# Routing weights expanded from 96 stacked bf16 rows in a three-part decoder layer

**Trace summary.** The page is one execution under the profiler, slowest core; times in us unless marked ns, Lnnn a source line. Parts: engine busy times, 40 slices in busy tenths (PEclk is TensorE's granted clock), DMA queues, the critical chain, the costliest instruction groups (busy, mean ns, idle before and its releaser), DMA issues. The chain is left out here.

```text
span 354.9 us, 7999 instructions
## 1 busy us (share of the span) xinstructions
PE 330.6 (93%) x2835; PEld 242.5 (68%) x2835; DVE 250.1 (70%) x839; ACT 191.6 (54%) x387; POOL 132.1 (37%) x214
## 2 busy tenths in 40 slices
PE   6789989999999999999999999999989999998993
PEld 6789866688756784876576958775655676643572
DVE  2842585248998735699998347899964868898636
ACT  4923835541358758342756874316789627456420
POOL 4382462325611432343554224432226635212301
PEclk9699999999999999999999999999999999899956
DMA  7945880376951016856620165763501063200001
GB/s 269 369 162 175 246 217 5 100 208 179 235 161 36 14 35 173 229 170 144 166 86 17 28 171 163 210 155 85 134 7 37 2 166 111 85 6 0 3 0 59
DMA packets 26360, 42.77 MB, mean 121 GB/s; under 512 B 7469, under 2 KB 18361, under 8 KB 24017
## 3 DMA queue, kind: packets, MB, share of 16 engines
q1 hardware_dynamic: 26009, 41.72, 42.0%
q10 hardware_dynamic: 312, 0.55, 0.4%
HBM read 29.48 MB, written 12.32 MB: 118 GB/s over the span
## 5 line engine op out<-in xcount | busy, mean ns | idle before, releaser
L752 ACT ACTIVATE pa<-bank_a 128x512 f32<-128x512 f32 x64 | 35.9, 601 | 15.0 <-PE bank_a L1206 13.4
L981 DVE CUSTOM_DVE_ANT_0 x<-bank_b,mraw 128x128 bf16<-128x128 f32 x192 | 42.2, 284 | 1.0 <-PE bank_b L1264 0.8
L890 DVE TENSOR_REDUCE nma<-bank_a 128x4 f32<-128x512 f32 x64 | 40.5, 681 | 1.6 <-PE bank_a L1189 1.2
L1095 PE MATMUL bank_a<-xH,wH 128*128 128x256 f32 x128 | 36.9, 289 | 0.6 <-DVE xL L871 0.6
L1096 PE MATMUL bank_a<-xL,wH 128*128 128x256 f32 x128 | 36.0, 281 | 0.0
L1097 PE MATMUL bank_a<-xH,wL 128*128 128x256 f32 x128 | 35.9, 281 | 0.0
L758 ACT ACTIVATE pb<-bank_b 128x512 f32<-128x512 f32 x54 | 30.0, 603 | 6.6 <-PE bank_b L1275 3.7
L881 DVE SCALAR_TENSOR_TENSOR qr<-bank_a,bqk,qkp 128x256 f32<-128x256 f32 x32 | 14.0, 478 | 24.7 <-ACT qkp L723 24.7
L628 POOL TENSOR_TENSOR qkp<-qr,qkp 128x512 bf16<-128x512 f32 x16 | 18.6, 1166 | 32.1 <-DVE qkp L886 32.1
L723 ACT ACTIVATE qkp<-bank_a,bqk 128x256 bf16<-128x256 f32 x32 | 13.4, 471 | 29.9 <-PE bank_a L1097 27.1
L743 ACT ACTIVATE bank_b<-mT 128x512 f32<-128x512 f32 x48 | 27.8, 608 | 2.4 <-DVE x2T L1051 1.1
(11 more groups left out here) (216 smaller groups left out, 825.3 us busy)
## 6 DMA issues: line engine op xcount, KB each, us to landing
scr_q<-qkp SPq DMA_DIRECT2D x8, 384.0 KB, 3.3
qs<-scr_q SPq DMA_DIRECT2D x8, 384.0 KB, 4.4
scr_k<-qkp SPq DMA_DIRECT2D x8, 384.0 KB, 2.9
ks<-scr_k SPq DMA_DIRECT2D x8, 384.0 KB, 4.7
scr_x<-xp SPq DMA_DIRECT2D x8, 384.0 KB, 2.7
qx<-scr_x SPq DMA_DIRECT2D x8, 384.0 KB, 4.0
wraw<-in_L_attn_attn_qkvw_dram SPq DMA_DIRECT2D x2, 1024.0 KB, 8.9
qs<-scr_q SPq DMA_DIRECT2D x8, 256.0 KB, 4.8
```

The costliest lines, as they stand in the source:

```text
L752: act.activation(pa[:, n % NP, :], pa_bank(i, *step)[:], ACT.Exp, scale=HD ** -0.5).then_inc(*ra.is_empty(i, *step))
L890: dve.tensor_reduce(nma[:, b, 4 * j:4 * j + 4], pa_bank(i, *step)[:].rearrange("p (m t) -> p m t", m=KT), AX.X, ALU.max, negate=True).then ...
L981: last = dve.tensor_tensor_reduce(unread[:, part * P:(part + 1) * P], pb_bank(i, *step)[:, r * P:(r + 1) * P], mraw[:], -1.0, -LOWEST, ALU ...
L1095: pe.matmul(dst, lh, rh, start=kt == 0, stop=False)
```

**Timings so far.**

| | before |
|---|---|
| runs (us) | 354.52, 354.98, 360.04; median 354.98 |
| span of the profiled execution (us) | 354.9 |
| TensorE products, busy (us) | 330.6 (93%) |
| VectorE, busy | 250.1 (70%) |
| ScalarE, busy | 191.6 (54%) |
| GpSimd, busy | 132.1 (37%) |
| granted clock, slices 1 to 38 of 40 | 0.9 of full speed, but 0.6 in slice 2 and 0.8 in slice 35 |
| granted clock, last two slices | 0.5 and 0.6 |

**Computes.**

```python
x = _layernorm(x + self_attention(x))              # x: 8 x 128 x 512, 32 heads of 16
x = _layernorm(x + cross_attention(x, ctx_1024))   # 8 kv heads, 128 x 128 mask
# the feed-forward part, E = 8 experts:
xf = x.reshape(-1, H)
routing = softmax(xf @ gate_w.T, axis=1)           # 1024 x 8
in_scale  = routing @ in_channel_scale             # 8 x 512
out_scale = routing @ out_channel_scale            # 8 x 512
out = xf * in_scale @ sign(weight).T * out_scale + bias
x = _layernorm(x + out)
```

**Modification.** The softmax weights of a sequence are split into three bf16 parts and laid out as six blocks of 16 columns (part 0, 0, 0, 1, 1, 2; eight columns of each are used, the rest are zeros). One bf16 transpose makes 96 rows of them. The scale tables are split once, and stacked to match (part 0, 1, 2, 0, 1, 0), so that one bf16 product over 96 rows adds the six part products. The weights are split by GpSimd in groups 0 to 2 and by VectorE in the last. Two steps, `cs` and `csd`, split the tables and stack them by DMA; GpSimd also clears two tiles at the start. `rc` has a buffer of its own now, and the waits for its sharing are gone. ORDER has the two new steps and is the same otherwise; UNREAD is the same.

```diff
+PITCH = 16
+RR = 6 * PITCH
-    C0.rows B0.ldc:0 A1.ldq:0 A0.pv:1,5 A0.pv:1,6 A1.ldq:1 A0.pv:1,7 B0.xt:0 ...
+    C0.rows C0.cs B0.ldc:0 A1.ldq:0 A0.pv:1,5 A0.pv:1,6 A1.ldq:1 A0.pv:1,7 B0.xt:0 ...
-    ... B0.st:0,4 B0.ldc:1 A1.lc
+    ... B0.st:0,4 B0.ldc:1 A1.lc C0.csd
-        icf = sb("icf", [E, H], F32)
-        ocf = sb("ocf", [E, H], F32)
+        cs6 = sb("cs6", [RR, 2, H], BF16)
-        rT = sb("rT", [E, TOK], F32)
+        es = sb("es_parts", [P, GB, 6, PITCH], BF16)
+        er = sb("er", [P, GB, E], F32)
+        rT = sb("rT", [RR, TOK], BF16)
-        rc = at("rc", [P, P], F32, xr)
+        rc = sb("rc", [P, P], F32)
...
# sync
+                elif thread == "C" and name == "csd":
+                    sp.wait_ge(cs_split, 4)
+                    for k, c in enumerate((0, 1, 2, 0, 1, 0)):
+                        sp.dma_start(cs6[k * PITCH:k * PITCH + E], cs_parts[:, c]).then_inc(cs_stacked, 16)
# gpsimd
+            pool.memset(es[:], 0.0).then_inc(ld_zeros, 1)
+            pool.memset(cs6[:], 0.0).then_inc(ld_zeros, 1)
...
+            def split_routes(i, b):
+                rb.wait_emptied(pool, i, "rt", b)
+                if i == 0:
+                    pool.wait_ge(ld_zeros, 1)
+                pool.tensor_copy(es[:, b, 0:3, 0:E], el[:, b, :]...broadcast_to([P, 3, E])).then_inc(route_split[b], 1)
+                pool.wait_ge(route_split[b], 4 * i + 1)
+                pool.tensor_tensor(er[:, b, :], el[:, b, :], es[:, b, 0, 0:E], ALU.subtract).then_inc(route_split[b], 1)
+                pool.wait_ge(route_split[b], 4 * i + 2)
+                pool.tensor_copy(es[:, b, 3:5, 0:E], er[:, b, :]...broadcast_to([P, 2, E])).then_inc(route_split[b], 1)
+                pool.wait_ge(route_split[b], 4 * i + 3)
+                pool.tensor_tensor(es[:, b, 5, 0:E], er[:, b, :], es[:, b, 3, 0:E], ALU.subtract).then_inc(route_split[b], 1)
...
+                elif thread == "B" and name == "rt" and i < LAST:
+                    split_routes(i, step[1])
+                elif thread == "C" and name == "cs":
+                    pool.wait_ge(ld_cs, 32)
+                    pool.tensor_copy(cs_parts[:, 0], cs_raw[:]).then_inc(cs_split, 1)
+                    pool.wait_ge(cs_split, 1)
+                    pool.tensor_tensor(cs_rest[:], cs_raw[:], cs_parts[:, 0], ALU.subtract).then_inc(cs_split, 1)
+                    pool.wait_ge(cs_split, 2)
+                    pool.tensor_copy(cs_parts[:, 1], cs_rest[:]).then_inc(cs_split, 1)
+                    pool.wait_ge(cs_split, 3)
+                    pool.tensor_tensor(cs_parts[:, 2], cs_rest[:], cs_parts[:, 1], ALU.subtract).then_inc(cs_split, 1)
# scalar
+                    if i == 0 and b == 0:                       # step cx
+                        act.wait_ge(cs_stacked, 96)
-                    act.activation(rT[:, tokens(step[1])], pb_bank(i, *step)[0:E, 0:P], ACT.Copy)...
+                    act.activation(rT[:, tokens(step[1])], pb_bank(i, *step)[0:RR, 0:P // 2].bitcast(BF16), ACT.Copy)...
# vector
-                    for k in range(GB):                         # step xt; the same in step ctx
-                        if earlier("ctx", k, place):
-                            dve.wait_ge(c_third[k], earlier("ctx", k, place))
...
                     rb.wait_emptied(dve, i, "rt", b)            # step rr
+                    if i == LAST:
+                        ...                                     # the same four steps, on VectorE
                     dve.tensor_tensor(rl[:, b:b + 1], sl[:, b:b + 1], sl[:, b:b + 1], ALU.mult)...
# tensor
-                    rb.wait_emptied(pe, i, "rt", b)
-                    pe.transpose(dst[0:E, 0:P], el[:, b, :], idf[:])...
+                    pe.wait_ge(route_split[b], 4 * i + 4)
+                    pe.transpose(dst[0:RR, 0:P // 2].bitcast(BF16), es[:, b].rearrange("p c e -> p (c e)"), idb[:])...
...
-                        pe.wait_ge(ld_cs, 32)
+                        pe.wait_ge(cs_stacked, 96)
-                        last = pe.matmul(dst[:, k * P:(k + 1) * P], icf[:, kt * P:(kt + 1) * P], rT[:, tokens(b)], ...)
+                        last = pe.matmul(dst[:, k * P:(k + 1) * P], cs6[:, 0, kt * P:(kt + 1) * P], rT[:, tokens(b)], ...)
-                    pe.matmul(dst[:], rT[:, tokens(step[1])], ocf[:], start=True, stop=True)...
+                    pe.matmul(dst[:], rT[:, tokens(step[1])], cs6[:, 1, :], start=True, stop=True)...
```

More of the change, by code:

```diff
@@ L62 @@
     A0.st:1,3 A0.st:1,4 A0.pv:1,1 A0.pv:1,2 A0.pv:1,3 A0.xb A0.op:0 A0.st:1,5 A0.st:1,6 A0.n1:0 A0.pv:1,4 A0.st:1,7
-    C0.rows B0.ldc:0 A1.ldq:0 A0.pv:1,5 A0.pv:1,6 A1.ldq:1 A0.pv:1,7 B0.xt:0 A0.ot:1,0 A0.ot:1,1 A1.q:2 B0.ldx:0
+    C0.rows C0.cs B0.ldc:0 A1.ldq:0 A0.pv:1,5 A0.pv:1,6 A1.ldq:1 A0.pv:1,7 B0.xt:0 A0.ot:1,0 A0.ot:1,1 A1.q:2 B0.ldx:0
     A0.ct:1 B0.ctx:1 A1.q:3 A1.ldk:0 A0.op:1 A1.xb A1.ldk:1 B0.s:0,0 B0.s:0,1 B0.s:0,2 A1.v:1 A0.n1:1 B0.s:0,3 B0.xt:1
@@ L66 @@
     A1.s:0,4 A1.s:0,5 B0.sd:0,2 A1.s:0,6 A1.s:0,7 B0.ldx:1 A2.xt:0 A2.xt:1 B0.st:0,0 B0.st:0,1 A1.mt:0 A1.s:1,0
-    A1.s:1,1 B0.sd:0,3 B0.sd:0,4 B0.st:0,2 B0.st:0,3 B0.sd:0,5 B0.sd:0,6 A1.s:1,2 A1.s:1,3 B0.st:0,4 B0.ldc:1 A1.lc
+    A1.s:1,1 B0.sd:0,3 B0.sd:0,4 B0.st:0,2 B0.st:0,3 B0.sd:0,5 B0.sd:0,6 A1.s:1,2 A1.s:1,3 B0.st:0,4 B0.ldc:1 A1.lc C0.csd
     A1.s:1,4 B0.pv:0,0 A1.s:1,5 A1.s:1,6 B0.st:0,5 A1.s:1,7 B0.ot:0,0 B0.sd:0,7 B0.st:0,6 A1.st:0,0 B0.st:0,7
@@ L137 @@
 LAID = {"sd": "st", "sm": "s"}
-NO_BANK = ("sd", "sm", "xb", "lc", "cp", "ldq", "ldk", "ldx", "ldc", "n1", "n2", "n3", "w", "ow", "sign", "rows", "vs")
+NO_BANK = ("sd", "sm", "xb", "lc", "cp", "ldq", "ldk", "ldx", "ldc", "n1", "n2", "n3", "w", "ow", "sign", "rows", "vs", "cs", "csd")
 LEFT = ("A", NG - 1, "n1", GB - 1)
@@ L225, in decoder_layer @@
 def decoder_layer(nc, x, ctx_1024, mask, qkvw, qkvb, ow, ob, fw, fb, gate_w, in_cs, out_cs, out, scr_q, scr_k, scr_x, scr_c):
-    es = ExitStack()
-    with es:
+    stack_of = ExitStack()
+    with stack_of:
         def sb(name, shape, dt):
-            return es.enter_context(nc.sbuf_tensor(name, shape, dt))
+            return stack_of.enter_context(nc.sbuf_tensor(name, shape, dt))
         def sem(name):
-            return es.enter_context(nc.semaphore(name))
+            return stack_of.enter_context(nc.semaphore(name))
         wH = sb("wH", [P, KT, QBLK], F32R)
@@ L325, in decoder_layer @@
         bperm = at("bperm", [2 * KT, P], F32, x2, 3 * KB)
+        cs_raw = at("cs_raw", [E, 2, H], F32, wide_b)
+        cs_rest = at("cs_rest", [E, 2, H], F32, pb)
         ffn = sb("ffn", [P, 3, H], F32)
+        cs_parts = at("cs_parts", [E, NPART, 2, H], BF16, ffn)
         def ffn_tiles(tag, host, skip):
@@ L341, in tile @@
             return (apart[b] if i == NG - 1 else shared)[name]
-        bank_a = [es.enter_context(nc.psum_tensor(f"bank_a{k}", [P, H], F32)) for k in range(4)]
-        bank_b = [es.enter_context(nc.psum_tensor(f"bank_b{k}", [P, H], F32)) for k in range(4)]
+        bank_a = [stack_of.enter_context(nc.psum_tensor(f"bank_a{k}", [P, H], F32)) for k in range(4)]
+        bank_b = [stack_of.enter_context(nc.psum_tensor(f"bank_b{k}", [P, H], F32)) for k in range(4)]
         ra = Ring("A", [sem(f"full_a{k}") for k in range(4)], [sem(f"empty_a{k}") for k in range(4)])
@@ L359, in decoder_layer @@
         ld_w = {k: sem(f"ld_w{k}") for k in (1, 2)}
+        ld_zeros = sem("ld_zeros")
         ld_ob, ld_fb, ld_next, vb_split = sem("ld_ob"), sem("ld_fb"), sem("ld_next"), sem("vb_split")
@@ L386, in decoder_layer @@
         half_sum, y_half = seq_sems("half_sum", "y_half")
-        top_made, route_made = seq_sems("top_made", "route_made")
+        top_made, route_made, route_split = seq_sems("top_made", "route_made", "route_split")
+        cs_split, cs_stacked = sem("cs_split"), sem("cs_stacked")
         zh_made, zl_made, y_made, out_stored = seq_sems("zh_made", "zl_made", "y_made", "out_stored")
-        def earlier(name, b, place):
-            return sum(step[0] == "B" and step[2:4] == (name, b) for step in ORDER[:place])
         def parts_of(i):
@@ L437, in high_view @@
             return high if piece == 4 else high.rearrange("p (m d h) -> p m d h", m=2, d=HD)
-        block = es.enter_context(nc.Block())
+        block = stack_of.enter_context(nc.Block())
         @block.sync
@@ L477, in _ @@
             sp.dma_start(fbias[:], fb.partition_broadcast(P)).then_inc(ld_fb, 16)
-            sp.dma_start(icf[:], in_cs).then_inc(ld_cs, 16)
-            sp.dma_start(ocf[:], out_cs).then_inc(ld_cs, 16)
+            sp.dma_start(cs_raw[:, 0], in_cs).then_inc(ld_cs, 16)
+            sp.dma_start(cs_raw[:, 1], out_cs).then_inc(ld_cs, 16)
             for thread, i, *step in ORDER:
@@ L600, in split_max @@
                 pool.tensor_tensor(np_[:, b, 2, :], nr[:, 0, :], np_[:, b, 1, :], ALU.subtract).then_inc(parts_done, 1)
+            def split_routes(i, b):
+                rb.wait_emptied(pool, i, "rt", b)
+                if i == 0:
```

(33 more changed lines are left out.)

**Effect.** The kernel now needs 3.6% more time.

The changed kernel takes 367.95 us (median of four, 366.28 to 369.54) against 355.82 us before (median of four): 1.036 times as long, 95% interval 1.031 to 1.042. The ratio leaves out the run before that took 360.04 us, which was in the chip's slower state. The kernel is slower by about 12 us, where 352.5 us was forecast.

The account below looks back on a forecast made before the run. The prediction took TensorE as the busiest engine (330.6 of 354.9 us), part of it unread products. It summed -7 (shorter products) + 2 (weight split) - 0.5 (tail) + 3 (table split) = -2.5 us, to 352.5 us, 80% range 345 to 359.

Parts of the forecast that it names:

- What the shorter products save: TensorE's two expansions: 14.4 us less work, 1.8 us a sequence; outside the last group 7 of 10.8 us reach the end.
- What the split costs at the six middle transposes: Four dependent GpSimd steps before each transpose, 1.2 us; other products in between, so 0.3 us each, 2 us lost.
- The one-time split of the scale tables: GpSimd, ahead of the second attention's query parts: four steps of some 2.3 us, 9 us of work, 3 us lost.
- The tail: Last group, split on VectorE: the second sequence's transpose moves from 338.95 past 341 us, shorter expansions about pay: -0.5 us.
- The strongest way to the other side: Table split holds GpSimd 9 us, TensorE stalls, VectorE-paced stretches swallow the rest: 360 us; 3 us transpose stalls more, 363.
- Slower by over 2%: Whole kernel: the outcome of being slower by over 2%, given a chance of 0.10.

**Why the prediction was wrong.**

The main cause of the 12 us is the split of the routing weights into bf16 parts. With it left out, and all else of the change in place, the kernel took 351.7 us against 368.0 with it, 16.2 us less; in a kernel that splits the scale tables earlier, leaving it out took the time from 369.7 to 355.6 us, 14.1 us less. That is more than the shorter products give. Where the time goes is seen in the start of the same TensorE product in four traces, the first product of the logits. In the third the split is left out; in the fourth products that nothing reads are added into TensorE's longest waits:

| start (us) | before | after | after, no split | after, waits filled |
|---|---|---|---|---|
| in group 0, ahead of the first split | 121.28 | 125.33 | 126.19 | 125.00 |
| in the last group | 331.75 | 344.49 | 332.08 | 339.10 |
| span | 354.9 | 364.4 | 349.8 | 360.3 |

Between the first two rows lie the six sequences of groups 0 to 2. The forecast for them was 5 us gained (7 from shorter products, 2 lost to the split). Against the kernel before, the changed one loses 8.7 us there; without the split it gains 4.6 us; with the waits filled it loses 3.6 us. Point by point:

- **What the shorter products save: the work nearly right, what reaches the end outside the last group too large.** The forecast took 14.4 us of work from TensorE's two expansions. They went from 19.9 to 7.4 us, 12.5 us less. Of the 7 us that were to reach the end from the first six sequences, 4.6 us did, even without the split. That kernel, with the tables' cost of 3 to 4 us still in it, was 5.5 us faster than the one before, but its lead arises in the last group: at 332 us it was still 0.3 us behind.
- **What the split costs at the six middle transposes: the step that failed.** The forecast counted 0.3 us each, 2 us in all, because "the order leaves other products in between". It priced the four steps and the products behind the exponential, but did not look at what else stood in GpSimd's queue. TensorE waited 2.03, 1.34, 2.35, 1.06, 0.79 and 2.96 us there, 10.5 us. Two of these waits (2.03 and 2.35 us) are not at the transpose of the weights but at that of the attention's maxima: their old split on GpSimd now stands behind the new one, which itself waits for the exponential. At the longest, the new split stood behind two steps of 1.16 and 1.44 us. With the clock below, the split costs 13.3 us over these six sequences (8.7 lost with it, 4.6 gained without). With one split step instead of four the kernel still took 360.9 us, 9.2 us above the one without any split, so a shorter chain alone does not mend it.
- **The clock was not in the sum.** At these waits TensorE's granted clock fell to 1.2 GHz for 17.0 us in the middle of the kernel, against 3.4 us before. With products that nothing reads added into the longest waits, the clock stayed at 2.4 GHz there and the time fell by 6.4 us, to 361.6 us, while the split went on holding TensorE up; 5.1 of the 13.3 us are gone with it. Fewer products alone did not lower the clock: without the split the products were as few, and the clock fell once, for 3.4 us.
- **The one-time split of the scale tables: right in kind, a little small.** The forecast had 9 us of GpSimd work and 3 us lost. It was 6.7 us of work (74.33 to 81.00 us), since two of the four steps are casts, which took 1.03 us each and not 2.3. GpSimd's last step for the second attention's queries stood behind it and began at 80.97 us, where it had begun at 76.66; TensorE then waited 2.03 us for the queries, where it had not waited. Moving the tables' split into a stretch in which GpSimd was idle gave back 4.1 us (363.9 us).
- **The tail: the mechanism right, the size off.** The last transpose did come late, behind the other sequence's half product, with 2.37 us of wait. The forecast set the shorter expansions against that and counted -0.5 us. By the last two rows of the table the tail gained 3.2 us (a lag of 12.7 us became 9.5), and 5.4 us without the split. The clock has a part in both: low from 337.7 to 347.9 us in the kernel before, it stayed high until 362.0 in the changed one and until 347.2 in the one without the split. Why it stayed high there, and how much of the gain is its, was not tested.
- **The strongest way to the other side** had the direction, but its main term was the split of the tables, for 360 us; stalls at the transposes were to add 3 us, for 363. It was the other way round: 3 to 4 us for the tables, 14 us or more for the split. "Slower by over 2%" had a chance of 0.10. The sizes were set without the queue and without the clock.

So the balance of the measured outcome: without the split and without the tables' cost the kernel would be some 10 us faster than before (an estimate: the 5.5 us measured without the split, and the 4.1 us of the tables), through the shorter products and, in the tail, a clock that stays high; the split takes 14 to 18 us (14.1 in the kernel with the tables split earlier, 16.2 here between the medians, 17.7 with each set against the kernel before beside it), of which 6.4 come back when the waits are filled; the tables take 4.

**What to carry to other kernels.**

A small step put on an engine that is mostly idle (GpSimd, 37% busy) is not free if the engine works in order: look at what stands ahead of it in its queue when its input arrives, and at what stands behind it while it waits for that input. Price both, at every place the step is put, from the timeline of that engine. On a busy TensorE such a wait can cost once as a wait and a second time as clock: here waits of 1.34 to 2.96 us in the middle of the kernel came with 17 us at half the clock, worth 6.4 us, while waits of 0.79 and 1.06 us, and one of 2.37 us near the end, came with none.

**What the hardware showed beside this.**

Two of VectorE's steps from and to SBUF, the on-chip memory, took longer beside a GpSimd cast. They are from the kernel after, beside GpSimd's table split:

```profile
74.33 1.03 POOL L701 CAST cs_parts<-cs_raw 8x1024 bf16<-8x1024 f32 x1
74.41 1.23 DVE L962 TENSOR_SCALAR x<-x,mva,rsa 128x512 f32<-128x512 f32 x1 [1.06 <-POOL rsa L633]
...
77.69 1.03 POOL L705 CAST cs_parts<-cs_rest 8x1024 bf16<-8x1024 f32 x1
77.75 1.26 DVE L975 CAST xp<-xr 128x512 bf16<-128x512 f32 x1
```

With the tables split elsewhere the same two steps took 0.55 and 0.43 us. Each began after the cast and ended 0.28 us after it, so the two casts held VectorE up for 1.5 us in all. The Trainium skill, "SBUF — State Buffer", section "SBUF: two separate sides", describes it as an exclusive lock on a port pair that the two engines share: who starts first holds it for the whole instruction and the other blocks. These rows agree.

GpSimd's smallest steps hardly depend on their size: a cast of 24 columns took 0.20 us, of 48 columns 0.22, of 32 columns 0.21. Over 1,024 columns of eight partitions a cast took 1.03 us and a subtraction 2.20 us.
